# One rotation of three fill banks, one copy out of a left fill's bank, and fills and norms placed anew in the slots

### What does this kernel compute?

```python
x = x + layernorm(attn(layernorm(x)))          # x: 16 x 512 x 128, float32
x = x + layernorm(ffn(layernorm(x)))
# attn: 16 heads, q, k, v of 32 each, GAMMA = 0.99, a recurrence over the 512 tokens:
C_prev = GAMMA * C_QV
G   = GAMMA * G   + k_t[:, None] * (k_t @ C_prev)[None, :]
S_K = GAMMA * S_K + k_t[:, None] * k_t[None, :]
C_QV = C_prev + q_t[:, None] * v_t[None, :]
o_t = q_t @ (S_K @ C_QV - G)                   # then the heads' outputs @ Wo
# ffn: hidden 512, ternary weights with a scale for each output
h = silu(x @ w1 * s1) * (x @ w2 * s2)
h = gelu(h @ h1 * sh1); h = gelu(h @ h2 * sh2); h @ w3 * s3
```

### Which lines change?

The transposes of `turn_qp` lose their own bank (ps_t); they and the fills now take turns on three banks (`POOL_BANKS = 3`) in the order in which TensorE issues them. For units 1 to 3 a left fill is copied from PSUM to `left` once, and the copies for `right` (one of 128 partitions, two of 32) read `left` in SBUF; the bank is given back after the first copy. ln1 moves from slot -3 to -4; xt stays in slot -2, while the first left and kv fills go behind the transposes there, and kv 1 behind those of slot -1. xt2 moves to the end of slot 7, gu from slot 7 to 8, h1, h2, w3 and ln3 by half a slot to a slot. The first unit's and the last unit's fills get other banks, among them the two of `ps_aw`. The branch on zero low halves of the weights stands one slot later.

```diff
-FIRST_SLOT, BRANCH_SLOT, END_SLOT = -2, 7, 30
-FILL_AT = {("xt", 0): (-2, 0.2), ("left", 0): (-2, 0.6), ("kv", 0): (-2, 0.7),
-           ("left", 1): (-1, 0.3), ("kv", 1): (-1, 0.4), ("left", 2): (-1, 0.5),
-           ("kv", 2): (0, 0.1), ("left", 3): (0, 0.2), ("kv", 3): (0, 0.6),
-           ("wo", 0): (5, 0.0), ("xt2", 0): (7, 0.0),
-           ("gu", 0): (7, 0.6), ("gu", 1): (7, 0.7), ("gu", 2): (7, 0.8), ("gu", 3): (7, 0.9),
-           ("h1", 0): (8, 0.8), ("h1", 1): (8, 0.9), ("h2", 0): (9, 0.8), ("h2", 1): (10, 0.1), ("w3", 0): (10, 0.9)}
+FIRST_SLOT, BRANCH_SLOT, END_SLOT = -2, 8, 30
+FILL_AT = {("xt", 0): (-2, 0.1), ("left", 0): (-2, 0.8), ("kv", 0): (-2, 0.9),
+           ("left", 1): (-1, 0.1), ("kv", 1): (-1, 0.7), ("left", 2): (-1, 0.8),
+           ("left", 3): (0, 0.1), ("kv", 2): (0, 0.2), ("kv", 3): (0, 0.5),
+           ("wo", 0): (5, 0.0), ("xt2", 0): (7, 0.6),
+           ("gu", 0): (8, 0.6), ("gu", 1): (8, 0.7), ("gu", 2): (8, 0.8), ("gu", 3): (8, 0.9),
+           ("h1", 0): (9, 0.2), ("h1", 1): (9, 0.9), ("h2", 0): (10, 0.2), ("h2", 1): (10, 0.6), ("w3", 0): (11, 0.2)}
...
-NORM_AT = {"ln1": -3, "ln2a": 5, "ln2b": 6, "ln3": 10}
+NORM_AT = {"ln1": -4, "ln2a": 5, "ln2b": 6, "ln3": 11}
...
-F_BANKS = 2
-X_BANK, T_BANK, OE_BANK, SK_BANK = 2, 3, 4, 5
+POOL_BANKS = 3
+X_BANK, OE_BANK, SK_BANK, A_BANK, W_BANK = 3, 4, 5, 6, 7
...
-LAST_BANKS = {"gu": (X_BANK, SK_BANK, OE_BANK, T_BANK), "h1": (X_BANK, SK_BANK), "h2": (OE_BANK, T_BANK), "w3": (X_BANK,),
-              "wo": (T_BANK,)}
+LAST_BANKS = {"gu": (X_BANK, SK_BANK, OE_BANK, A_BANK), "h1": (W_BANK, X_BANK), "h2": (SK_BANK, OE_BANK), "w3": (A_BANK,)}
...
     for s in range(FIRST_SLOT, END_SLOT):
-        for u, kind, n in mid_fills(s) + end_fills(s):
-            if u == 0 and (kind, n) in FIRST_BANKS:
+        turned = [(s - 1, "turn", 0)] if pair_at(s - 1) and pair_at(s - 1)[4] < NC - 1 else []
+        for u, kind, n in mid_fills(s) + turned + end_fills(s):
+            if kind != "turn" and u == 0 and (kind, n) in FIRST_BANKS:
...
-                b, turn = turn, 1 - turn
+                b, turn = turn, (turn + 1) % POOL_BANKS
...
+            "turn": lambda s, n: [(s_qpn, update_number(s) + 1)],
...
             def turn_qp(s, u, j, g0, c, cu):
...
-                if k >= 1:
-                    pe.wait_ge(s_qpn, k)
+                f, before = PLACE[s, "turn", 0]
+                if before:
+                    wait_read(*before)
...
                     act.wait_ge(s_left, i + 1)
...
-                    m = fn(left[:, b, n], f_2[f], ACT.Copy)
+                    fn(left[:, b, n], f_2[f], ACT.Copy).then_inc(s_leftc, 1)
                     if u == 0:
-                        m.then_inc(s_leftc, 1)
                         return
...
-                    fn(right[:, b, n], f_2[f], ACT.Copy).then_inc(s_q, 1)
+                    act.wait_ge(s_leftc, i + 1)
+                    fn(right[:, b, n], left[:, b, n], ACT.Copy).then_inc(s_q, 1)
                     act.wait_ge(s_q, i + 1 - NG)
                     for hh in range(2):
                         q = 64 * hh
-                        m = fn(right[q + DK:q + 2 * DK, b, n], f_2[f][q:q + DK], ACT.Copy)
-                    m.then_inc(s_leftc, 1)
+                        m = fn(right[q + DK:q + 2 * DK, b, n], left[q:q + DK, b, n], ACT.Copy)
+                    m.then_inc(s_qc, 1)
```

More of the change, by code:

```diff
@@ L87, in end_fills @@
     return [f for f in fills(slot) if fill_place(*f)[1] >= 0.5]
-F_BANKS = 2
-X_BANK, T_BANK, OE_BANK, SK_BANK = 2, 3, 4, 5
-FIRST_BANKS = {("left", 0): 1, ("right", 0): X_BANK, ("left", 1): T_BANK, ("right", 1): OE_BANK, ("kv", 0): 0, ("kv", 1): 1,
-               ("left", 2): 0, ("right", 2): T_BANK, ("left", 3): 1, ("right", 3): OE_BANK}
-LAST_BANKS = {"gu": (X_BANK, SK_BANK, OE_BANK, T_BANK), "h1": (X_BANK, SK_BANK), "h2": (OE_BANK, T_BANK), "w3": (X_BANK,),
-              "wo": (T_BANK,)}
+POOL_BANKS = 3
+X_BANK, OE_BANK, SK_BANK, A_BANK, W_BANK = 3, 4, 5, 6, 7
+FIRST_BANKS = {("left", 0): 1, ("right", 0): X_BANK, ("left", 1): 2, ("right", 1): OE_BANK, ("kv", 0): 0, ("kv", 1): 1,
+               ("left", 2): 2, ("right", 2): OE_BANK, ("left", 3): 0, ("right", 3): 1, ("kv", 2): 2, ("kv", 3): OE_BANK}
+LAST_BANKS = {"gu": (X_BANK, SK_BANK, OE_BANK, A_BANK), "h1": (W_BANK, X_BANK), "h2": (SK_BANK, OE_BANK), "w3": (A_BANK,)}
 def placed():
@@ L101, in placed @@
     for s in range(FIRST_SLOT, END_SLOT):
-        for u, kind, n in mid_fills(s) + end_fills(s):
-            if u == 0 and (kind, n) in FIRST_BANKS:
+        turned = [(s - 1, "turn", 0)] if pair_at(s - 1) and pair_at(s - 1)[4] < NC - 1 else []
+        for u, kind, n in mid_fills(s) + turned + end_fills(s):
+            if kind != "turn" and u == 0 and (kind, n) in FIRST_BANKS:
                 b = FIRST_BANKS[kind, n]
-            elif u == U - 1 and kind in LAST_BANKS:
+            elif kind != "turn" and u == U - 1 and kind in LAST_BANKS:
                 b = LAST_BANKS[kind][n]
             else:
-                b, turn = turn, 1 - turn
+                b, turn = turn, (turn + 1) % POOL_BANKS
             out[u, kind, n] = b, last.get(b)
@@ L111, in placed @@
     return out
-PLACE = placed()
 WARM_START, WARM_NORM = 11, 7
@@ L135, in pair_before @@
     return PER_U * (u - 2) + NG // 2 + n // 2
+PLACE = placed()
 TABLES = [("ident", P), ("tri", P), ("dmask", P), ("pmask", NC * P), ("rscale", T), ("kappa", NC), ("eps_t", NC),
@@ L222, in build @@
         ps_aw = ctx.enter_context(nc.psum_tensor("ps_aw", [P, 2, 512], F32))
-        ps_x, ps_t = bank("ps_x"), bank("ps_t")
-        ps_oe, ps_sk = bank("ps_oe"), bank("ps_sk")
-        ps_f = [bank("ps_f0"), bank("ps_f1"), ps_x, ps_t, ps_oe, ps_sk]
+        ps_x, ps_oe, ps_sk = bank("ps_x"), bank("ps_oe"), bank("ps_sk")
+        ps_f = [bank("ps_f0"), bank("ps_f1"), bank("ps_f2"), ps_x, ps_oe, ps_sk, ps_aw[:, 0, :], ps_aw[:, 1, :]]
         aw_v = ps_aw[:].rearrange("p k (y t) -> p y k t", y=4)
         x_v = ps_x[:].rearrange("p (y t) -> p y t", y=4)
-        t_v = ps_t[:].rearrange("p (y t) -> p y t", y=4)
         o_v = ps_oe[:, 0:2 * P].rearrange("p (i t) -> p i t", i=2)
@@ L232, in build @@
         f_v = [b[:, 0:TU].rearrange("p (c d) -> p c d", c=NCU) for b in ps_f]
-        f_2 = [b[:].rearrange("p (n t) -> p n t", n=2) for b in ps_f]
+        f_2 = [b[:, 0:2 * TU].rearrange("p (n t) -> p n t", n=2) for b in ps_f]
+        f_4 = [b[:, 0:4 * P].rearrange("p (y t) -> p y t", y=4) for b in ps_f]
         s_ident, s_table, s_scale, s_last = sem("ident_loaded"), sem("tables_loaded"), sem("scales_loaded"), sem("output_weights_loaded")
@@ L244, in build @@
         s_left, s_right, s_kv = sem("left_ready"), sem("first_right_ready"), sem("kv_ready")
-        s_q = sem("queries_and_keys_copied")
+        s_q, s_qc = sem("queries_and_keys_copied"), sem("queries_copied")
         s_leftc, s_rightc, s_kn, s_vn = sem("left_copied"), sem("right_scaled"), sem("k_copied"), sem("v_copied")
@@ L371, in turn_qp @@
             def turn_qp(s, u, j, g0, c, cu):
-                k = update_number(s)
                 pe.wait_ge(s_p, s + 1)
-                if s == 0:
-                    wait_read(0, "right", 2)
-                if k >= 1:
-                    pe.wait_ge(s_qpn, k)
+                f, before = PLACE[s, "turn", 0]
+                if before:
+                    wait_read(*before)
                 for y in range(4):
                     g, r = g0 + y // 2, y % 2
-                    m = nc.tensor.transpose(t_v[:, y, :], left[:, u % 2, g, r, cols(cu)], ident)
+                    m = nc.tensor.transpose(f_4[f][:, y, :], left[:, u % 2, g, r, cols(cu)], ident)
                 m.then_inc(s_t, 1)
@@ L450, in outputs @@
                 if s == 0:
-                    wait_read(0, "right", 3)
+                    wait_read(0, "kv", 3)
                 else:
@@ L682, in _ @@
                     act.wait_ge(s_t, k + 1)
-                    fn(qpn[:], t_v, ACT.Copy).then_inc(s_qpn, 1)
+                    fn(qpn[:], f_4[fill_bank(before[0], "turn", 0)], ACT.Copy).then_inc(s_qpn, 1)
                 for f in end_fills(slot):
@@ L920, in _ @@
                     if kind == "left" and u:
-                        pool.wait_ge(s_leftc, NG * u + n + 1)
+                        pool.wait_ge(s_qc, NG * (u - 1) + n + 1)
                         t = (u % HALVES) * TU
```

### What did one profiled run look like?

How to read it: one execution, slowest core, us unless ns; L and a number is a source line. 1 busy time by engine, 2 the same in 40 slices (tenths; PEclk the granted TensorE clock), 3 DMA queues, 4 the chain that set the end, 5 groups by cost and what they waited for, 6 DMA issues and landing times.

```text
span 261.9 us, 7239 instructions; the slowest of 8 cores (257.1 to 261.9 us)
## 1 busy us (share of the span) xinstructions
PE 209.6 (80%) x3089; PEld 187.9 (72%) x3089; DVE 144.3 (55%) x341; ACT 125.3 (48%) x235; POOL 100.0 (38%) x119
## 2 busy tenths in 40 slices
PE   6698859998978575979987484999998585969990
PEld 2597748897957464878976384889998474849980
DVE  3556793695893722426674931452576941281664
ACT  3226326887244546475543446376353533314820
POOL 1199623879500315547301413817302061190011
PEclk9689777999986976899999857699999977697996
DMA  6996000000000000000000000000000000000001
GB/s 126 251 280 205 3 1 5 1 3 5 1 3 3 0 3 0 3 0 3 5 1 3 20 0 0 4 3 3 3 3 3 23 1 3 0 0 3 0 14 34
DMA packets 5825, 6.64 MB, mean 25 GB/s; under 512 B 544, under 2 KB 3872, under 8 KB 5792
## 3 DMA queue, kind: packets, MB, share of 16 engines
q1 hardware_dynamic: 5792, 6.15, 8.6%
HBM read 5.62 MB, written 0.52 MB: 23 GB/s over the span
## 4 chain that ended last, share of the span: by engine, by line
PE 50%; DVE 23%; ACT 12%; issue 9%; POOL 2%; DMA 2%; POOLq 0%; SPq 0%; ACTq 0%; DVEq 0%
PE ps_f L341 8%; PE ps_f L342 8%; PE ps_aw L394 5%; PE ps_x L413 5%; PE ps_f L340 4%; PE ps_aw L357 4%; PE ps_x L368 3%; DVE dm L857 2%; DVE pm L856 2%; DVE wt L867 2%; DVE xn L770 2%; ACT right L625 2%; DMA left<-w_left 2%; ACT left L615 2%; PE ps_f L518 2%
## 5 line engine op out<-in xcount | busy, mean ns | idle before, releaser
L918 POOL TENSOR_TENSOR root<-ve,minus_half 128x2 f32<-128x2 f32 x16 | 11.1, 691 | 88.4 <-DVE ve L752 67.7
L691 ACT ACTIVATE left<-ps_x 32x512 f32<-32x512 f32 x32 | 18.8, 589 | 30.3 <-PE ps_x L413 30.1
L923 POOL TENSOR_TENSOR right<-right,table 128x512 f32<-128x512 f32 x12 | 15.3, 1279 | 44.7 <-ACT right L625 44.6
L867 DVE TENSOR_TENSOR wt<-ps_aw,table 128x1024 f32<-128x1024 f32 x16 | 19.6, 1222 | 19.5 <-PE ps_aw L394 19.3
L856 DVE TENSOR_TENSOR pm<-ps_aw,table 128x1024 f32<-128x1024 f32 x16 | 19.5, 1222 | 10.5 <-PE ps_aw L357 10.4
L394 PE MATMUL ps_aw<-right,left 64*128 64x128 f32 x256 | 20.8, 307 | 3.1 <-DVE dm L857 2.0
L394 PEld LDWEIGHTS ps_aw<-right,left 64*128 64x128 f32 x256 | 17.6, 209 | 5.8 <-issue 4.6
L793 DVE TENSOR_TENSOR vn<-ps_f,table 128x256 f32<-128x256 f32 x16 | 6.8, 423 | 24.5 <-ACT kn L634 24.5
L857 DVE TENSOR_TENSOR dm<-ps_aw,table 128x1024 f32<-128x1024 f32 x16 | 19.4, 1214 | 0.0
L357 PE MATMUL ps_aw<-right,left 32*128 32x128 f32 x256 | 18.6, 283 | 0.8 <-POOL flag L946 0.8
L413 PE MATMUL ps_x<-pm,kn 128*32 128x128 f32 x256 | 19.2, 298 | 0.0
(11 more groups left out here) (201 smaller groups left out, 638.8 us busy)
## 6 DMA issues: line engine op xcount, KB each, us to landing
table<-tables SPq DMA_DIRECT2D x1, 744.0 KB, 8.0
left<-w_left SPq DMA_DIRECT2D x2, 256.0 KB, 6.7
left<-w_kv SPq DMA_DIRECT2D x2, 256.0 KB, 7.4
gel<-w SPq DMA_DIRECT2D x2, 256.0 KB, 10.2
pre<-h SPq DMA_DIRECT2D x2, 256.0 KB, 9.7
ot<-h SPq DMA_DIRECT2D x2, 256.0 KB, 8.9
x<-h SPq DMA_DIRECT2D x2, 256.0 KB, 9.6
out<-outt SPq DMA_DIRECT2D x4, 128.0 KB, 2.1
```

What stands on the lines that cost most here:

```text
L691: m = fn(left[q:q + DK, u % 2, g0:g0 + 2, :, cu * P:(cu + 1) * P].rearrange("p g r t -> p (g r) t"), x_v[q:q + DK, :, :], ACT.Copy)
L867: tt(heads(wt), aw_v, per_head(tri), ALU.mult).then_inc(s_wt, 1)
```

### What were the times without the change?

| | |
|---|---|
| device time, median of 3 runs (lowest to highest) | 264.78 us (261.38 to 264.97) |
| profiled execution: its own time | 263.71 us |
| its span, slowest core (all cores) | 261.9 us (257.1 to 261.9) |
| busy: PE, PE weight load | 209.6 us (80%), 187.9 us |
| busy: DVE, ACT, POOL | 144.3, 125.3, 100.0 us |
| chain that ended last | PE 50%, DVE 23%, ACT 12%, issue 9%, POOL 2%, DMA 2% |
| mean granted TensorE clock, cores | 0.867 to 0.909 |

### Did it help?

Change in run time: -6.4%.

The changed kernel takes 246.52 us (median of 4 runs, 246.0 to 247.15) beside 264.32 us of the kernel before (median of 4 runs, 261.38 to 264.97). It is faster by 17.8 us. The ratio estimated from the runs is 0.936, with a 95% interval of 0.9275 to 0.9446; the two medians divided give 0.933.

The account below looks back on a forecast made before the run. TensorE sets the pace between 40 and 220 us; of 28.8 us of waits in front of fills about 24 are within reach, some 60% return, leaving about 10: 264.8 - 10 = 255 us, 80% range 246 to 264.

Parts of the forecast that it names:

- five kinds of wait: TensorE's idle time in front of fills: 11.2 + 5.3 + 5.2 + 3.8 + 3.3 = 28.8 us, each acted on by the change.
- 5.3 us without a named releaser: Mostly a kv fill behind the bank that xt_lo still reads; carried and the transposes now stand between.
- The term that was too small: Of about 24 us of waits within reach, some 60% turn into new waits, leaving about 10 us of gain.
- The norm, the largest term of 11.2 us: Six waits of the normalised input's transposes for the norm's last step; ln1 earlier and xt2 later should end them.
- xt_lo, 5.2 us: Waits from left and kv fills right behind xt; carried and the transposes now stand between.
- The early release of the left bank, 3.8 us: Fills wait for the third and fourth copy out of a left bank; it now comes free after the first.
- The gate bank, 3.3 us: Waits of gate fills on two banks, 3.3 us, eased by a third bank.
- A crowded slot 8: Slot 8 holds three projection fills and all four gate fills: one reason why some 60% of about 24 us returns.
- The shared rotation of banks: Transposes wait for banks behind the v copy and masks, about 1 us in 12 slots: 272 us; slower had 0.09.

### Why the forecast of 255 us was too high by 8.5 us

The measured 246.52 us lies just inside the range that was given, 246 to 264 us. The direction was right, and the account of where the time would be gained was so only in part.

**The main cause.** The kernel is 17.8 us faster mainly because fills and norms stand in new places: with the places alone, two fill banks and the old copies, it took 249.13 us, 13.9 us less than before. The largest single part of it is that the feed-forward's fills (with their norm and the branch) stand up to a slot later. Moving only them took 7.7 us off the kernel before; taking only this out of the changed kernel cost 9.5 us. The third bank and the single copy gave 8.3 us without the new places, but on top of them only 2.6 us, which is not clear of the noise.

Before, slots 7 and 11 held left 1, kv 1 and left 2, two left fills with four copies on ScalarE each, and xt2 and the four gate fills besides. Now they hold the first three and xt2, and the gate fills come in slot 8 or 12 with one left fill and two kv fills; the later steps h1, h2 and w3 go where there was room. Slots 7 and 8 together went from 32.5 to 23.0 us and slots 11 and 12 from 37.3 to 26.4 us, with 28 and 14 matmuls fewer; slots 9 and 10, and 13 to 15, took 14 and 30 matmuls more and changed by only +1.2 and -1.5 us (slowest cores). With the feed-forward's fills back in their old places, TensorE waited longer in slots 7 to 12 for VectorE's masked weights (5.7 us beside 2.7), for ScalarE's SiLU (3.4 us beside 1.4) and for the norm (2.7 us beside none). Which of the moved fills carries most of it was not tried.

The third bank in the rotation is worth about 5.6 us once the new places stand (249.13 us with the new places and the old banks, 243.55 us with the new places, three banks and the old copies). The attention fills' and ln1's new places are worth 6.5 us with two fill banks (255.62 to 249.13 us), and nothing that can be told with three banks and the single copy as long as the gate fills stand in the old slots (254.66 and 256.0 us). The single copy seems to cost 3.0 us: with all four copies on the bank again the changed kernel took 243.55 us, and the intervals of the two still overlap. The parts don't add up; why the attention fills' places pay in one case and not in the other was not tried.

**Direction and ground: right.** That TensorE sets the pace, that its idle time stands in front of fills, and that a part of the 28.8 us in five kinds of wait (for the norm, 5.3 us without a named releaser, for xt_lo, for a left fill's copies, for a gate bank) would become new waits, all held.

**The term that was too small.** The forecast took 24 us of waits as within reach and let 60% return, 10 us of gain. The median core's idle time did fall by 10.3 us, from 54.6 to 44.3. That these two agree is luck. In the slowest cores the five kinds of wait went from 28.8 to 14.9 us, and those for the masks, the masked weights and the copy of k grew by 14.3 us (7.0, 3.7 and 3.6); of the waits that fell, the largest bought no time that can be told (below), and the largest single gain, the gate fills out of slots 7 and 11, had no term in the sum.

And the sum stopped there: it held matmul time fixed. PE's busy time fell too, by 7.1 us (203.7 to 196.6 us in the median core), with the same matmuls, mainly because TensorE spent less time at 1.2 GHz: by the records of the granted clock 36.1 us in place of 49.5 us (median core, without the last 4 us of the span). In slot 7 of the trace of before the low clock follows two gaps: matmuls of the gate fills start 0.12 us apart, also after an idle time of 1.92 us, and 0.21 us apart after a second one of 1.68 us. So a gap can cost twice, though not each one does. PE was busy for 40.7 us of the time at 1.2 GHz before and for 30.6 us after; at 2.4 GHz that work takes half, so 5.0 of the 7.1 us are the clock's by this count, and 2.1 us stay open.

The Trainium skill, "TensorE: Matmul & The Clock Gate", section "HAM oscillation — how this bites in real kernels", describes the same two costs of a wait, its own length and a burst at half speed behind it, for a kernel that waits for DMA; the trace agrees with its steps of 0.12 and 0.21 us. How much the clock is worth with the same instructions is seen in the kernel in which only the feed-forward's fills had moved: one of its cores went through slots 7 and 8 in 23.6 us at a granted clock of 1.00, another in 30.3 us at 0.70, with 5.7 and 4.8 us idle.

**The norm, the largest term of 11.2 us: misjudged.** The norm a slot earlier was to end TensorE's wait for it. The wait did fall to 6.6 us, and with ln1 back in its old slot it was 10.9 us again; but the kernel then took 245.88 us (246.52 with ln1 moved). The norm of unit 1 came to stand ahead of slot 1's masks, and PE waited 6.6 us there in place of 2.0 us. Its two last steps took 2.36 us while GpSimd was splitting weights; at 88.03 us in the trace of before, where GpSimd stood idle, the same two steps of another norm took 0.60 us. The Trainium skill, "SBUF — State Buffer", section "Who interferes with whom", says that VectorE's tensor_scalar can take a port pair that it shares with GpSimd, and that the later of the two blocks; the trace fits that, as the steps end at 30.44 us and GpSimd's last split at 30.36 us, and no run took the splits away.

**xt_lo, 5.2 us: wrong.** xt_lo is the low half of the transposed input that the first left fill waits for. With xt ahead of `carried` (the matmuls of the carried state) and the transposes the wait should have gone; it is 5.3 us. The 5.3 us without a named releaser, forecast on the same ground, did go, with the new places alone as well. These rows of the changed kernel's PE in slot 6 (core 1) show the longest of the three waits for xt_lo:
```profile
79.42 1.06 PE L370 MATMUL ps_x<-right,skbd 128*128 128x128 f32 x8
80.32 0.60 PE L381 MATMUL ps_f<-table,left 128*128 128x128 f32 x4
83.68 0.55 PE L342 MATMUL ps_f<-xt_hi,wl_lo 128*128 128x256 f32 x1 [2.77 <-DVE xt_lo L781]
```
and of its VectorE:
```profile
80.35 1.22 DVE L856 TENSOR_TENSOR pm<-ps_aw,table 128x1024 f32<-128x1024 f32 x1
81.48 1.21 DVE L857 TENSOR_TENSOR dm<-ps_aw,table 128x1024 f32<-128x1024 f32 x1
82.61 0.60 DVE L843 SCALAR_TENSOR_TENSOR ebd<-ps_oe,table,ebd 128x128 f32<-128x128 f32 x2
83.12 0.41 DVE L781 TENSOR_TENSOR xt_lo<-ps_f,xt_hi 128x256 fp32r<-128x256 f32 x1
```
xt_lo stands behind the two masks and the spreading of E in VectorE's order, 2.8 us from 80.35 us on; `carried` and the transposes are done at 80.92 us, so here PE waits for the masks whatever its own order.

**The early release of the left bank, 3.8 us: wrong.** A left fill's bank, given back after the first copy, was to end the wait for the third and fourth. That wait has gone, yet with all copies back on the bank the kernel took 243.55 us. In the changed kernel gate fills wait 3.6 us for the copy of k instead, which comes behind the left fills' copies on ScalarE; those copies have become no fewer, the two narrow ones take 629 ns from SBUF in place of 587 ns from PSUM, and in slot 8 it is 2.64 us from the first of them to the copy of k, in place of 2.33 us.

**The gate bank, 3.3 us: hardly eased.** A third bank was to shorten the gate fills' wait; it is 3.0 us, and with the banks and the single copy but the old places it was 7.2 us.

**The fears.** A crowded slot 8, with three projection fills and four gate fills, was to give back much of the gain. Slot 7 of the kernel before had held as many and xt2 besides, two of them left fills, and slots 7 and 8 together went from 32.5 to 23.0 us. The shared rotation of banks was the way to a slower kernel; the transposes of `turn_qp` show no wait for a bank in the trace of after.

### What carries over to other kernels?

Where TensorE's gaps stand beside a granted clock below 1, look for two prices of a gap: its own length and the matmuls behind it that run at the low level. Here that was 10.3 us of idle time and 7.1 us of busy time. Before moving a step to end a wait, look at what it will stand in front of on its own engine (the norm in front of the masks), and at what stands in front of the one that is waited for (the masks ahead of xt_lo): moving the consumer on TensorE helps only as far as the producer's queue allows. A slot that holds much more independent work than its neighbours, with copies of one engine in a row, is a good first place to look: here moving such work away was worth 7.7 us in the kernel before and 9.5 us in the changed one, a third bank with an earlier release 8.3 us with the old places and 2.6 us with the new ones.

### What was not expected of the hardware?

- Small f32 steps on VectorE took up to seven times as long while GpSimd worked: the two steps of L770 (128x128) 2.36 us beside 0.60 us, and rstd on 128x2 elements 1.12 us beside 0.16 us. The masks of 128x1024, with one operand in PSUM, took 1.21 to 1.23 us at either time.
- A kernel with hardly different idle time (44.7 and 44.3 us in the median core) can have another clock: 23.9 us at 1.2 GHz with all copies out of the bank, 36.1 us with one, and in slots 7 and 8 a granted clock of 1.00 on all eight cores beside 0.85 on all eight. So the sum of the gaps alone does not tell the clock. What sets it between these two was not separated.
